# Gate of the last part: 0.5 g (1 + tanh(g/2)) in place of the Silu function, on an interleaved four-layer kernel

## What was changed

ScalarE computes tanh of half the gate (the scale held in DQ2 gets the factor 0.5) in place of Silu. VectorE has one more operation of 128x512 per piece, (tanh + 1) times B0, before the multiplication that was there; B0 is read again by it. The scale DQ of the second multiplication now contains DQ2, so that 0.5 g comes out of the two. The five strings of ORDER are written anew: the same number of steps of each thread on TensorE, ScalarE, GpSimd and the DMA queues, and 160 steps more of the last part on VectorE (672, from 512), since a waiting pair of its operations may now have other threads' work between.

```diff
@@ ORDER: all five strings are rewritten @@
 ORDER = {
...
 @@ vector, last(q) @@
                     ins = v.tensor_scalar(Q1B[:, u * D:(u + 1) * D], CL[:, u * D:(u + 1) * D],
                                           sbk[:, T2][:, one(u)], HMAGIC, ALU.mult, ALU.add)
                 ins.then_inc(E["b_q1"], 1)
-                v.tensor_scalar(sbk[:, DQ], sbk[:, T1], wmean[:, 3:4], None, ALU.mult)
-                v.tensor_scalar(sbk[:, DQ2], sbk[:, T1], wmean[:, 2:3], None, ALU.mult).then_inc(E["b_dq"], 1)
+                v.tensor_scalar(sbk[:, DQ2], sbk[:, T1], wmean[:, 2:3], 0.5, ALU.mult, ALU.mult).then_inc(E["b_dq"], 1)
+                dve.wait_ge(E["b_dq"], q + 1)
+                yield from ch.spaced(v.scalar_tensor_tensor(sbk[:, DQ], sbk[:, T1], wmean[:, 3:4], sbk[:, DQ2], ALU.mult, ALU.mult))
                 for k in range(2 * TT):
                     yield
                     u, n = k // 2, k % 2
-                    if k == 0:
-                        dve.wait_ge(E["b_dq"], q + 1)
                     dve.wait_ge(E["b_silu"], 4 * q + k + 1)
                     hb = HBB[:, n * 512:(n + 1) * 512]
+                    yield from ch.spaced(v.scalar_tensor_tensor(hb, hb, 1.0, B0[:, :], ALU.add, ALU.mult))
                     v.scalar_tensor_tensor(hb, B1[:, :], sbk[:, DQ][:, one(u)], hb, ALU.mult, ALU.mult).then_inc(E["b_hb"], 1)
 @@ scalar, last(q) @@
-                    s.activation(HBB[:, n * 512:(n + 1) * 512], B0[:, :], ACT.Silu,
+                    s.activation(HBB[:, n * 512:(n + 1) * 512], B0[:, :], ACT.Tanh,
                                  scale=sbk[:, 6 * TT + u:6 * TT + u + 1]).then_inc(E["b_silu"], 1)
```

More of the change, by code:

```diff
@@ L110 @@
     "vector":
[L111 to L139, removed]
@@ L140 @@
-        "lalaabbrllalallbbbblbeaaallblllaaaaaaaalaaaaaaaaapaappplplplplpppppppppebblrllllbbbblbellllbllllllelleblbllrlbbb"
-        "eblblllblellllllllblblrelllblblbbblblellllbbrlllllebblbbbllllbllellllbbrelllllbbblebbllllbelllllllllblblrlllblbl"
-        "bblblbllllbblllllbblbbbllllbllllllllllllllllll",
-    "gpsimd":
[L144 to L151, removed]
@@ L152 @@
-    "scalar":
[L153 to L166, removed]
@@ L167 @@
-    "tensor":
-        "fffffffffaaaffaaffaaafffffaaafafaafafafffffaaeaefefefaeafeaeeeaeafefefeefefeaeeeaeaeeeefaefaeefaeaefaeeeeeeefeef"
-        "eefeeeeefeeefeeaeeaeeafeefeefeaefeeeaeaefaeaefefeefeeefeaeabefabfefbfeaeaeeaeafefeaeefefefeeabeabeaeleeblaefabfa"
-        "efabfaeeeeeeeeeeeefeefeefeeeeefeefeeaeeaefaefefefleaeaealfaeefeeaefeflefeaeaefalfefeefeaeaeefaefaefaeeefefeaealb"
-        "eaelbefefeelfefaleeallefaefalfaeefeeefbeabeabaeeeefeefaeaefaleafleeeaeeeeefeefeeeeefeeeelefeeeefaaefafflfeaeeaea"
-        "efaeeefaeefefefeaebealfeefabfefleaeeaeallefallefalefefefeaeaeaelbelbeeebalaefaelfaefabefeeebleeeeefleflefelfelfl"
-        "eeaealaeeeflealfbaebalfefableeaeebebfelfeefleeellefeefllaelaeefaefleelfeefelaeeeeeaebalebefebfaeefeaeebfeebfleel"
-        "eleealelfafleefalfeeeelbealbfaebafleefebefablefaeeeleeeeaflefaflafleelleelfaeaeafeelefaefalbfeebelbaeaealeeeebfe"
-        "baelfaefaelaeflleealleeelfeeeleflbeefbelbfeefleaeeflbafebflaeefleleelleeealfaeeefaeefelaelbeefbaeleebfeeleeeebel"
-        "eefabefalefalfleelleeelfaeefaefaelefalbefablebelefeelbaefeflbfalealeelleeflfaeefaealealfebefaebelbaealeaeebefleb"
-        "ealefaefallaeflleealeeeeleflbefelbeeeflbefeeflbeebleeeflalfeaflefaeeelefeflaeefaeeelbeaelfaeeeefaleebeleeabfeafe"
-        "lfaeeefeelbeeeeblleefelflaeelfaefaefalealeeelbeeablaeabefleefbeflbfaleelaeallefalfaeefeleflefbeeealbaealbeefeael"
-        "bafeaflbfeelaleaelleeflfefeleleefeefleeblefbebefleefaefelbeablleflefeflelfeefeeelelfebeflebeelaebeeeeeealbeeelbe"
-        "eleeleeeelleeleeeeeeaelealeebalebelbeeeealbefeflbeleleflleflfeafeelaflebelaebeleaebaeaelebfeelbalflaelleaelafeaf"
-        "leeelbeeabelbaealaeefabefbeeleeeleellfellfeflfeefefleflebelebelebeefaelbfebeleefllellfefleeeeleeleeebaleebeeblee"
-        "eableebeeleelleeeaeelleeleaeeleleeleeelaebeebelebelelelbeblelaelaeelaelabelbaelbeeeelbeaeblelalealalealeeeleleeb"
-        "elebelbeeeelbeelebllelleleeeeleeleeeleeeeeleeebebeeebleeeelbeeblleelleleeleleeleeelebeebelebelelelbebleleleelele"
-        "beleebeelbeelebelbelleelleeleeeeleeeleeebleebeeleebeeeleebeelbeelllllllllbblblllblbllllblblblblbllllllllllllll",
@@ L185 @@
-    "sync":
-        "xxggmzzzzcrrgrrgrrgrrogbbmxrrgorrgbmxrrgwwlwrroglmrrlwxgyorlwrgymlwrrxygwlyrrlwgyowlyrmwrylgxrlwrgoymlwrrxygwlob"
-        "rrygmcxlwrryglyrrgwylwowlymrrgxwlrryogwlmrryxgwloryrgwlmyrrsxgbblworrygcwlmyxrrlgyyrrgwlywwolmrrgxlwyrrogwlmyrrx"
-        "gswlbbcyrrwlmogyxrrwglyrwrlsogbbymcwxrlrgywlrrgyosclwbbylwmryrxgwlyorrgwslbbryrmclwgxrryogwlygrsmrbwlbxycrrogwly"
-        "mrgrxwlsybbclwrrgygorrwlysmbblywxclwrryoggwrrylsmwlbbyrxrcogglwyrrswmlbbycxrorgwlgrrymxwlsrbbycwlrggyowlrrsyrbbw"
-        "lmcyxlwroggyrrwlywlysmrbbclwxroggyrrwmlsxyrbbclworggyrmrwlxysrrgbbwlcyogrrwlysrrwbblcyogrrlwymlwrrywlsybblywcxwl"
-        "ysbblwcyomrwlrrryxsbblwcymxwlyswoblbycwlyswolbbyclwywlymswylbbclwywlsybbcwlyswlbbycwlyswlcybblywwlywylscbblwywls"
-        "ybbclwywlsybblcyyyscbbsbbcss",
+        "ccwwwwwwwwwwwwwwwwwwwwwwwwwwwwwwwwwwwwcfwfwfwfffwfwwfwfwfffwwfwwwfwwfwfwfwwffwwwwfwwwwwwcawafwfwfwffawawawfawawf"
@@ new lines @@
+        "awawawawfafawfffwwfawawfawawawawafawfawfffawawrwwwwwwfcwwwwfwfwffwaffawwfwawawawfwfwfffwafawawafawawaawawawafawa"
+        "fwafffawawawpawpapwpwpwpfpcpwpwpwpwpfpfwpfwwpfpfawawwfwawawfawwwfwfawfffawawfawawaafawfwfwfffawawawawawawaaaaawf"
+        "wcwwewwwffffwafwafwwfawawawwfwfwfffwawaweafawawafaawwafawafwafwaffawawawawaapwpwpfpwepcpwpwpfpwpfwpfwwpfpfapwpap"
+        "wwwfwawawefawwfwfawfffawawaweawafaawfwawawfawfawfawawawfefawawaawfcwefwfwfwwffawawwwwawawawfwfwwfawfabefffawawaf"
+        "awwfaaawawawfawfabfawffawarwawaawwewcfwfwfbfwfwwfwwafawbfwbawabawfwfwfwfffwawawaeafawabaafwfwwafffawawawabawabaw"
@@ new lines @@
+        "abaapwpfpwprwpwplpcplwplwplpfpapepfapfwpffwlbawawwawwfwalawfaweafawfawfaawfflawawfawawefawabalawfawwfaaffefwwwlw"
+        "lfwlbwlbwwwbwwwlalafwfcfwffbwwalawfaleflawfalwfaffflawawawfaaalawawawfawawafawfawfaawwwefflwwwwwwwwlflwlcllbwbwr"
+        "wawawwwfefalfawffalwwwwwlwfalawfalalwfalfabfffaabwfbwabawefabalfalfawfawawwffalaalblwlwlwfwlwwwwwwwlwceafafwfwfl"
+        "afwwalwalbllbfrwwawawawalafalaawwfwealafwalafffwalabalfalbawaapbpfplpbplepbpfpwplpfwplpflplbplfpfpwwlwwwlfwwewww"
+        "wlclwlallafwfwfweffwawwflawlfawwfwflfffalawlflalwawawawbfblaleaarwfawfawflfflawlawlawwllawbfbawbawbbaalwwwwwwwwb"
@@ new lines @@
+        "wcefafwfaffwbwwlflablawlfalwwfrwfwfffwwwwflablabefablalflfalfblabaawffwawawawawwalafalawabaawwwlwlwlwlwlwealacww"
+        "wfalfawfafwwwfwwwlfalwalwfalafalbfabfffaearwawfawawfalawalawawfawfaaflfflwlblwwlbfbwblwelbwwwawalwlwlawalbalclww"
+        "fawafwafwafafwwalaawaweawawawawalafalwalwaaplplfpwpwpwpfpfwpflpffwplpfpwpepwwplplflwlflwfwfffewwwlwlwwfwclwlelfl"
+        "wlfafwffalwwwawawawewlfwwfawawawfafwfffawawaawfwwwfawawfawfawfawbffberawawawawfaawwwbwbfbfwbfwwbffawawwcbbawebaw"
+        "arwwwwlflwlwllfawawfafwfabffabflblbfbawwlflfalelfaawlffabawawlawlawawfawawaalwlwlclwllfafwfaffwwwwlaweawawwwwlfl"
@@ new lines @@
+        "wlawllawfawawfawlfalfffaawbawbfarwwelflawlflawlfabfawbaffbalblbawaawwwlflwlwlblwlcwfwfwelfwafawwafwlawlalfllwfww"
+        "wfawlafwlafffwbablarlafelalaaflawawawafawafwafwwlblbafbaabpfbpwlpwlpwlpflplwpbpwlpwpwpepwpwplpapacwwawlflaflallf"
+        "wffwwwlfelfawawfalfalfffalawlflaawawfaweawawawlflfawfffeawawalaalwlwlwwlfwlwwwwwwwlwawabwbwrawfawfaefwwffwwwbawb"
+        "awbabfawbfawawaawfawfawfffawbbfbawefrawawwflfawlfalwllffawbaabwbwbwlblfwcwlllwlblwfceflfalffawwwwawwlawlflalflww"
+        "flfwfffwewfwwawlfawawfafwfawawlalawwlffllawawawawawawawawalaalfebcblrwlwlalwlbabfbfwbbafwafawwwlblaffawawalaflel"
@@ new lines @@
+        "aflalafwfffawawawlawawawafawawlaapfpwpwpfpwpfwwlplfpwlpffellbpwbpwprwplpflpwpwwwwlblblblclbbfafwlfalfefwbawalalw"
+        "lflawlawwlfawlafawfawefffaaawawawawlflawlawllfawawawfelfaalfwwwwlfflwelwlflwwwwlwlwwwwlwlwlflalfafwfwwblbfawreaw"
+        "awlwcfwwwwwbfbawbfbbfawfffawawfawawwbbebfraaawfawfawfawlawlawlawllfafawaawbwblblbbfclflfwlfwlflbfwwwwelflawawflw"
+        "lawlawlalwfwfwfffwwlfwelwafawawafawwlfalfalawllffwawawawawawawawafawlblbaarcewlwlwlwlwwlbababflblbafwafwaffwlwlw"
+        "lblawlawawawleawawaaalawawawawwawawawlawlaalpllbpwbpwprwpwpwelplpwpwpwpwpwlplblblpwwlbpbpwbwlwlwewcbwlwlwlwlfllw"
@@ new lines @@
+        "wefwwwwwlfwfwfffwwflflwelwllfwfwfwfflwlecwlwlflflwlfwfwwlflfwwwwlwlwlflwlbbrlfeflfwfwfffwbababfbwbawawawwwbbfbfw"
+        "rfffwwwlawlawlallawawawebablblbbaffawafwlafwlablaflafwlawawwlaflaawwwlflelflwlfwfffwlawafwwafawawflfwfwwwwfwwlaf"
+        "lawelallawawawaawwaaalalafafafafafaablblrlllllbbblbelblalfallbaaallalalalelaaaaaaaaaalalaaaaapppppppplplblblplrp"
+        "pppppellllblblblbbllbellllllelflllllelflfffffllflellflffflffbebrffffffbbbbbfebbfbrffffflllllaaaaalblbfbbbfllflfl"
```

(53 more changed lines are left out.)

## What the kernel has to compute

```
x = x + L0_ffn(warp(x))                    # quantised feed-forward, Gelu
x = x + L1_moe(attention_pool(x))          # tanh and exp in the pool, 4 experts, 2 per token, Gelu
x = x + L2_freq(adapter_layernorm(x))      # Relu adapter, layer norm, frequency matrix
x = x + L3_ffn(L3_cond(x))                 # the "last part"

def L3_ffn(x):                             # x: 128 images x 64 rows x 256
    gate = silu(bitlinear(x, w_gate))      # silu(g) = g / (1 + exp(-g)); 256 -> 1024
    up = bitlinear(x, w_up)                # 256 -> 1024
    return bitlinear(gate * up, w_down)    # 1024 -> 256
# bitlinear: rows scaled by 127/absmax and rounded, weights rounded to -1, 0, 1 times their mean
```

## Baseline

| what | value |
|---|---|
| median of 3 runs | 2675.59 us (2666.07 to 2680.56) |
| profiled execution | 2674.77 us, span 2672.8 us |
| TensorE matmul busy | 2113.4 us (79%) |
| VectorE busy | 1804.2 us (68%) |
| ScalarE busy | 1627.2 us (61%) |
| L1388 Silu, ScalarE, one piece | 687 ns, 128 of them; the first piece's at 642.5 us |
| table loads of ScalarE, each 1283 ns | 139 and 17 at the two Gelu lines, 115 at Silu, 32 and 31 at the two Exp lines |

### One profiled run, no edit

How to read it: one execution, slowest core, us unless ns; L and a number is a source line. 1 busy time by engine, 2 the same in 40 slices (tenths; PEclk the granted TensorE clock), 3 DMA queues, 4 the chain that set the end, 5 groups by cost and what they waited for, 6 DMA issues and landing times. The chain is left out here.

```text
span 2672.8 us, 50696 instructions
## 1 busy us (share of the span) xinstructions
PE 2113.4 (79%) x12000; PEld 1626.8 (61%) x12000; DVE 1804.2 (68%) x7954; ACT 1627.2 (61%) x2787; POOL 991.2 (37%) x1092
## 2 busy tenths in 40 slices
PE   4004488788888888889888888878889999989975
PEld 2002267666666666667666666666667777777753
DVE  3458777678778877778787877877876553443444
ACT  0004356557657676667787776867668777656552
POOL 0034544445554554444535444443432221211110
PEclk9555589889998999999999999999999999999986
DMA  4552334444354435545554544554455446346432
GB/s 156 200 179 65 98 115 131 124 140 143 117 152 120 144 116 159 160 138 157 158 153 138 169 146 129 153 156 130 140 157 165 148 141 185 121 135 188 138 110 55
DMA packets 291314, 375.93 MB, mean 141 GB/s; under 512 B 127138, under 2 KB 234055, under 8 KB 276044
## 3 DMA queue, kind: packets, MB, share of 16 engines
q1 hardware_dynamic: 260016, 297.02, 36.5%
q0 software_dynamic: 28672, 68.21, 9.0%
q10 hardware_dynamic: 2332, 7.47, 0.7%
HBM read 291.23 MB, written 72.93 MB: 136 GB/s over the span
## 5 line engine op out<-in xcount | busy, mean ns | idle before, releaser
L1172 POOL DMA_INDIRECT w_win<-in_windows,w_idx x512 | 523.7, 1023 | 875.6 <-DMA w_win<-in_windows,w_idx 628.4
L836 DVE TENSOR_TENSOR w_prod<-w_win,w_hat 128x36 f32<-128x36 f32 x4096 | 539.7, 222 | 329.0 <-issue 322.5
L1547 PE MATMUL bank<-moe_w,moe_hidden_T 128*128 x2528 | 646.1, 397 | 24.9 <-DVE moe_y L1043 17.4
L1531 PE MATMUL bank<-moe_xT,moe_w_tile 128*128 128x256 f32 (+1 forms) x3008 | 648.9, 361 | 14.1 <-issue 7.4
L1531 PEld LDWEIGHTS bank<-moe_xT,moe_w_tile 128*128 128x128 f32 x3008 | 522.5, 199 | 88.9 <-issue 15.4
L1547 PEld LDWEIGHTS bank<-moe_w,moe_hidden_T 128*128 128x128 f32 x2528 | 475.9, 198 | 104.2 <-issue 43.4
L1348 ACT ACTIVATE moe_hidden_T<-bank,moe_b 128x256 f32<-128x256 f32 (+1 forms) x752 | 287.0, 436 | 193.4 <-PE bank L1531 157.5
L1206 POOL DMA_INDIRECT moe_y_back<-moe_out_sorted,rows_back x128 | 125.2, 978 | 282.4 <-DMA moe_y_back<-moe_out_sorted,rows_back 139.9
L1348 ACT ACT_TABLE_LOAD x139 | 178.3, 1283 | 73.8 <-PE bank L1531 58.5
L1192 POOL DMA_INDIRECT moe_in_sorted<-c,rows x128 | 137.0, 1071 | 216.0 <-DMA moe_in_sorted<-c,rows 78.0
L1129 DVE SCALAR_TENSOR_TENSOR hidden_back<-bank,back_stats,hidden_back 128x512 f32<-128x512 f32 x128 | 95.4, 746 | 130.2 <-ACT hidden_back L1388 117.9
(11 more groups left out here) (260 smaller groups left out, 3847.7 us busy)
## 6 DMA issues: line engine op xcount, KB each, us to landing
moe_w_tile<-in_moe_w SPq DMA_DIRECT2D x94, 1024.0 KB
L_cond_W<-in_L_cond_W SPq DMA_DIRECT2D x128, 256.0 KB
adapters<-in_adapter SPq DMA_DIRECT2D x128, 192.5 KB
gamma_beta<-in_gamma_beta SPq DMA_DIRECT2D x128, 128.0 KB
moe_x<-moe_in_sorted SPq DMA_DIRECT2D x64, 256.0 KB
moe_out_sorted<-moe_y SPq DMA_DIRECT2D x64, 256.0 KB
x_front<-in_x SPq DMA_DIRECT2D x32, 256.0 KB
w_win<-in_windows,w_idx POOLq DMA_INDIRECT x512
```

What stands on the lines that cost most here:

```text
L836: ins = v.tensor_tensor(out3, win, hy, ALU.mult)
L1172: gp.indirect_dma_start(out=V[:, g_ * WLEN:(g_ + 1) * WLEN], out_offset=None, in_=t["windows"], in_offset=bass.IndirectOffsetOnAxis(ap=idx ...
L1531: last = te.matmul((H0, H1)[r % 2][:, (f % FPU) * TILE:(f % FPU) * TILE + width(n)], W1[n % 3][:, d * F + f * P:d * F + (f + 1) * P], XT[: ...
L1547: last = te.matmul(Y[:, u * D:(u + 1) * D], hT[:, (f % (2 * FPU)) * TILE + u * P:(f % (2 * FPU)) * TILE + (u + 1) * P], ap(moe2, weight + ...
```

## On the chip

The edit cost 1.1% of the run time.

The changed kernel took 2707.51 us (2698.71 to 2715.37), the kernel before 2676.07 us on the same chip. The ratio is 1.0114, with a 95% interval of 1.0090 to 1.0137. The profiled execution has a span of 2707.9 us, 35 us over the span before.

What follows compares the result with a forecast made beforehand. The prediction took no single engine as saturated where the change acts, with TensorE leading from 1800 us. It expected 30 to 40 us back from roughly 230 us of TensorE idle time and gaps, giving 2643 us, range 2600 to 2682.

Steps and rivals of the forecast that it cites:

- what the change removes: ScalarE, gate and Gelu: the gate's 115 table loads and about 90 Gelu loads go, about 205 loads or 263 us.
- VectorE's wait set against the product: VectorE at the gate: 128 products of 0.746 us, 95 us, would fill 117.9 us idled before the old multiplication.
- A shorter way from bank to bank: Each gate piece: 1.283 us less for the load, 0.75 more for the product, some 0.5 us shorter.
- a gain of 30 to 40 us from ScalarE's relief: Last 2000 us: Gelu and gate arrive sooner, returning an eighth to a sixth of TensorE's roughly 230 us idle or in gaps.
- The way named for the other side: Until 1800 us VectorE with issue time is the limit; about 45 us of products land there; near 2700 us; slower: 0.16.
- the 20 us of relief: After 1800 us, within the strongest way to the other side: ScalarE's relief is worth only 20 us.

## Review

### Why the prediction was wrong

The forecast was 2643 us, in a range of 2600 to 2682, with 0.62 for faster. The measured time is 2707.5 us, and 0.16 stood for slower.

**Main cause.** The added multiplication lies on VectorE, whose work holds up the kernel until the warp has ended, and the table loads it buys off lay in ScalarE's slack. With the orders of the kernel before untouched, the product alone took 2727.9 us against 2689.2 (ratio 1.0176), Tanh alone 2692.1 (1.0004), both together 2723.2 (1.0140, interval 1.0080 to 1.0200). That is the loss of the whole change, 1.0114 (1.0090 to 1.0137), within the intervals. Taking only the product out of the changed kernel, new orders kept, gave 2695.0 us against 2684.4 (1.0041, interval 1.0026 to 1.0056): 0.7 of the 1.1% are the product's there too, and 0.4% stay without it. That 0.4% is what is left of two larger amounts: the new orders cost 1.8% with Silu and no product, and under them Tanh gives back 1.4%.

**Right: what the change removes.** About 205 loads of 1.283 us were to go, at the gate and at Gelu, since the attention's tanh never needed one. 206 went, and ScalarE's busy time fell by 262 us. The Trainium skill, "ScalarE: Activation LUTs", section "Table sets: the hidden batching unit", says that functions are loaded in named sets and that calls should be batched by set. The trace agrees: in the changed kernel Tanh runs among Gelu calls without a load in all its 160 uses, while the two lines with Exp needed 64 loads.

**A size that the Trainium skill would have set too high.** The Trainium skill, "ScalarE: Activation LUTs", section "What ACT_TABLE_LOAD costs", puts a switch at 1283 ns and a drain of about 1380 ns, 2.66 us together. This trace has the first and not the second. ScalarE in the kernel before, in order of time:

```profile
1600.00 1.23 ACT L1318 ACTIVATE q_front<-hidden_front,half_magic,front_tile_stats 128x1024 f16<-128x1024 f32 x1
1601.25 1.28 ACT L1388 ACT_TABLE_LOAD   x1
1602.55 0.69 ACT L1388 ACTIVATE hidden_back<-bank,back_stats 128x512 f32<-128x512 f32 x1
```

The load begins 0.02 us after the operation ahead of it and the gate 0.02 us after the load, so a switch costs 1.32 us here. ScalarE's fall by 262 us fits that: 206 times 1.28 us are 264.

**The step that failed first: VectorE's wait set against the product.** The prediction put 95 us of products beside 117.9 us in which VectorE waited for the gate, and took them to cancel. The two are not in the same stage. 111.9 us of the wait lie from 2100 us on, behind the warp, and 5.2 us between 600 and 2000 us. But under the old orders 71 of the 128 products come before the end of the warp (80 in the changed kernel), 48 us of work at 0.68 us each, on an engine that is busy for 1100 us and issues warp products for another 193 us of the 1400 from 600 to 2000 us. With the product alone the last warp step came 25 us later than with Tanh alone, and the part behind the warp was 2 us longer: in the stage with the waits the product was nearly free, in the other about half of its work was paid. Single profiled executions show 18 to 25 us for it, where executions of one kernel lie up to 33 us apart; the medians show 31 to 39.

**A shorter way from bank to bank, which did not come.** The prediction had a piece's way shorter by some 0.5 us, the load of 1.283 us less and 0.75 us more for the product. With both in place under the old orders, TensorE waited 39.9 us for the gate's multiplications to free a bank, from 600 us to the end of the warp; with Tanh alone it was 14.0, with the product alone 36.4, in the kernel before 14.3. The product brought that wait and the missing loads took none of it away. It is as large as the delay of the warp, and how far it is a cause of that delay stays open. Under the new orders it is 10.7 us with and without the product, which cost 0.7% all the same.

**The step that failed second: a gain of 30 to 40 us from ScalarE's relief.** The prediction expected back an eighth to a sixth of TensorE's gaps, put at roughly 230 us over the last 2000 (the trace has 264). With Tanh alone the kernel took 2692.1 us against 2689.2. ScalarE only waited longer for TensorE, at the experts' Gelu 262.7 us in place of 157.5, at the gate 78.2 in place of 27.4. The prediction itself had the number that says so: TensorE waited only 24.1 us in all for the gate's banks, and that wait ends with VectorE's multiplication and not with ScalarE's gate.

**The way named for the other side was the one that came.** VectorE as the true limit until 1800 us, with about 45 us of products landing there and a time near 2700 us, was set down as the strongest rival. Its mechanism holds, in that the product is paid while the warp runs. Its time came close partly by luck: the 45 us are more than the 31 to 39 us that the product cost by the medians, and the 20 us of relief set against them did not come under the old orders. The fault of the prediction was in the weight: the evidence for this way, 322.5 us in which VectorE issued warp products, had been written down and had no part in the forecast.

**The new orders.** The prediction took no account of them. They move the end of the warp from 2025 to 2167 us and shorten what follows by 107 us. With the old arithmetic they cost 1.8% by themselves (Silu, no product: 2732.6 us), and with that of the change they are no worse than the old ones. What stays open is why Tanh is worth 1.4% under them and nothing under the old ones, and whether a third order would turn the change into a gain. Part of why the product is cheaper under them is that another thread's operation follows most products and begins 0.60 us after them, where under the old orders the old multiplication begins 0.72 us after. That each set of orders suits the durations of its own arithmetic is argued and not shown.

The Trainium skill, "Perfetto Trace Analysis", section "Identifying the Most-Contended Engine", would have one compare engines by occupancy, but TensorE by MFU and its weight loads and not by matmul busy time. The Trainium skill, "Perfetto Trace Analysis", section "Optimization Strategy", adds that the most-contended engine can change between regimes. The trace of the kernel before agrees with both. Over the whole span VectorE's 68% stand above the 61% of TensorE's weight loads, while TensorE's 79% of matmul time pointed to the wrong engine. From 600 to 2000 us VectorE is busy for 79% against 66% for the weight loads, and with issue time its share is 92% (1294 of 1400 us). Behind the warp it is 45% against 69%.

### What to carry to other kernels

Before idle time of an engine is set against work that is added to it, ask for the waits of each stage by itself: here 95% of the wait lay in the stage where the engine had room, and more than half of the new work in the other. Count issue time as part of an engine's load. Work moved from ScalarE to VectorE is a gain only where ScalarE's wait ends last; 267 us of table loads were worth nothing under the old orders, where ScalarE then only waited longer for TensorE. When a change comes with a new order of work, run the new arithmetic under the old order as well: without it, the later warp and the slow start would have been read as the cause.

### What was not expected of the hardware

The first 600 us, where the gate does not act yet, lost TensorE work to the orders alone (281.9 us busy from 200 to 600 us before, 256.4 after, 257.8 with the new orders and the old arithmetic), and from 600 to 1000 us only 6 of these 25 us were made up (340.6 against 346.8 us). And what one set of table loads costs depended on the order of the surrounding work: 0 to 0.4% or 1.4%. The product cost 1.4 to 1.8% or 0.7%, a difference that is clear of the intervals only where the gate was Silu.
